# The norm of a graph layer from a quadratic form in place of squares, and the steps written out

## The chip, the core and the metric

The kernel runs on one core of a Trainium2 chip. The core has five engines with one instruction queue each, worked off in order: TensorE (PE; its weight loads are shown apart as PEld), VectorE (DVE), ScalarE (ACT), GpSimd (POOL) and SyncE (SP), which here only issues DMAs. Engines meet by semaphores. The metric is the device time of one execution in microseconds.

## The reference, cut to what matters

Two residual blocks on x of 32 graphs of 256 nodes with 128 features. The first is a dense graph layer, the second a mixture of experts whose gates come from attention over 524288 edges. The change touches the first alone:

```python
def _rmsnorm(h, w, eps=RMS_EPS):
    var = jnp.mean(jnp.square(h), axis=-1, keepdims=True)
    return h * jax.lax.rsqrt(var + eps) * w
neighbor_sum = jnp.einsum('bnm,bmd->bnd', adjacency, x)
agg = epsilon * x + neighbor_sum                      # x: layer norm of the input
h = jnp.einsum('bnd,dh->bnh', agg, W1) + b1           # 128 -> 512
h = jax.nn.silu(_rmsnorm(h, rms_weight))
out = jnp.einsum('bnh,hd->bnd', h, W2) + b2           # 512 -> 128
...
x = x + _L0_gnn_ref(_layernorm(x, axis=-1), adj, ...)
x = x + _L0_ffn_ref(_layernorm(x, axis=-1), ..., edge_index)
```

## The kernel before

The program has four stretches. Up to about 86 us VectorE sorts the edges' keys. Then comes the **graph phase**, which the change is about: the dense layer, one graph a step. Behind it TensorE and ScalarE run the experts, VectorE builds the lists of edges that every node owns, and GpSimd gathers the table rows of these edges, 384 indirect DMAs one after the other (line 564). The last stretch weighs and adds.

The graph phase is software pipelined: `step(i, p)` exists for TensorE, VectorE, ScalarE and SyncE, and in it an engine works on several graphs at once (`on(i, lag)` says which). The order in `step` is the order on the engine. On TensorE a step has, with the letters used below:

- T: four transposes of the adjacency of graph i into `bank_T` (line 609)
- TB: the table row of graph i-5 (line 620)
- H: h of graph i-1, four products of W1 with the 256 columns of `aggT` (line 627)
- A: the aggregated rows of graph i, transposed, two products of 256 columns (line 635)
- O: the output product of graph i-3, a bias (line 643) and eight products of 128 columns (line 646)
- R: the root of the norm of graph i-2, spread over the partitions (line 655)
- X: two transposes of graph i-4 (line 662)
- Q: the sums of squares of graph i-1, eight products with one column of ones (line 670)

An fp32 product appears in the trace as two weight loads and two matmuls.

VectorE in a step: `adjT` (adds epsilon to T, line 1221), the variances (1226 to 1233), a Newton iteration for three reciprocal roots at once with other work between its links (1190 to 1196), the two layer norms (1274, 1280), x1 (residual, needs O, 1287), u (four operations: h plus bias times the spread root, needs ScalarE's copy `rb` of R, 1293), and the statistics of x1. ScalarE: four squares of h with the bias (864), the copy `aggT` of A (869), `rb` (875), two copies of X (880, 881), four SiLU operations on u (887).

Beside that, steps 0 to 13 carry work for the lists: VectorE sorts (`sort_found`), and ScalarE does eight sign counts a step (`count_above`, line 844), 16 more ahead of step -2. In step 14 the result goes to GpSimd, which starts 128 window gathers (line 548). VectorE starts the lists behind the phase when these gathers and the stores of the table are done.

Steps -2 to 15 and 30 to 36 are written out; 16 to 29 run in a hardware loop with two steps in a turn (SyncE's loop runs from 6):

```python
def piped(eng, step, loop_from=LOOP_FROM):
    for i in range(FIRST, loop_from):
        step(i, i % 2)
    with eng.Fori(loop_from // 2, LOOP_TO // 2) as j:
        step(2 * j, 0)
        step(2 * j + 1, 1)
    for i in range(LOOP_TO, END):
        step(i, i % 2)
```

## Time and profile before

| | |
|---|---|
| median of 3 runs | 1101.46 us (1101.27 to 1101.98) |
| span of the profiled execution, first to last instruction | 1099.2 us |
| PE busy | 789.6 us (72%) |
| DVE busy | 885.9 us (81%) |
| ACT busy | 464.1 us (42%) |
| POOL busy | 579.7 us (53%) |

The shares are means over stretches with different limits, so they do not say what a step waits for. The views used below are the instructions of a line with their first and last start, the table of waits, busy time by stretch with the granted TensorE clock (1.00 is the upper level), and the instructions in order of time.

### The profile page before, as it was taken

How to read it: one execution, taken by the hardware profiler on the slowest of the kernel's cores; microseconds unless marked ns; L12 is line 12 of the kernel's file. 1: busy time of each engine (PE TensorE's matmuls, PEld its weight loads, DVE VectorE, ACT ScalarE, POOL GpSimd, SP SyncE). 2: the span in 40 equal slices, each digit the busy share in tenths (PEclk: the TensorE clock that was granted, in tenths of full speed). 3: DMA queues.
4: the chain of work that ended last, by engine and by line, in shares of the span. 5: the costliest groups of instructions: out<-in, count | busy, mean ns of one | idle time of the engine just before them, and what ended most of it. 6: DMA issues, size and time to landing. Idle time of an engine off the chain costs nothing. (4 is left out here: it accounts for less than half of the span.)

```text
span 1099.2 us, 17145 instructions
## 1 busy us (share of the span) xinstructions
PE 789.6 (72%) x4928; PEld 658.6 (60%) x4928; DVE 885.9 (81%) x2992; ACT 464.1 (42%) x1163; POOL 579.7 (53%) x529
## 2 busy tenths in 40 slices
PE   0002899999999988969999999999996203334323
PEld 0001788888888976857888888888885202121123
DVE  7999799977888877999699950488887788988388
ACT  1006899984555544534555555100001212525223
POOL 2000000007777761067777777888888777787400
PEclk9999788889999987988999999755555555665656
DMA  8000111112223112121222220000000112335401
GB/s 251 14 0 15 39 32 47 47 39 52 50 50 65 32 10 28 57 67 48 72 81 67 86 67 9 8 7 7 7 6 9 36 20 56 105 95 152 111 19 39
DMA packets 72785, 55.03 MB, mean 50 GB/s; under 512 B 32534, under 2 KB 65433, under 8 KB 72732
## 3 DMA queue, kind: packets, MB, share of 16 engines
q1 hardware_dynamic: 56204, 48.72, 13.8%
q0 software_dynamic: 16384, 5.54, 5.7%
q8 instruction: 18, 0.29, 0.1%
q14 instruction: 35, 0.29, 0.1%
q10 hardware_dynamic: 144, 0.20, 0.0%
HBM read 36.65 MB, written 17.76 MB: 49 GB/s over the span
## 5 line engine op out<-in xcount | busy, mean ns | idle before, releaser
L564 POOL DMA_INDIRECT sb_arena<-table,sb_arena x384 | 444.6, 1158 | 169.3 <-issue 116.7
L548 POOL DMA_INDIRECT sb_late<-lists,sb_window_at x128 | 128.1, 1001 | 281.7 <-DMA lists<-sb_arena 240.0
L728 PE MATMUL ps_four<-sb_late 128*128 128x64 bf16 x1064 | 136.8, 301 | 4.3 <-DVE sb_late L1374 1.3
L1372 DVE TENSOR_TENSOR sb_late<-sb_far_lo,sb_iota_lo 128x1792 bf16<-128x1792 bf16 x76 | 83.0, 1093 | 68.9 <-PE ps_four L728 65.9
L728 PEld LDWEIGHTS ps_four<-sb_late 128*128 128x128 bf16 x1064 | 122.5, 143 | 18.5 <-DVE sb_late L1374 16.1
L701 PE MATMUL ps_four<-sb_we,sb_arena 128*128 128x128 f32 x1024 | 132.0, 282 | 0.0
L701 PEld LDWEIGHTS ps_four<-sb_we,sb_arena 128*128 128x128 f32 x1024 | 119.8, 192 | 14.7 <-issue 14.7
L693 PE MATMUL ps_H<-sb_x2nT,sb_we 128*128 (+1 forms) x512 | 124.6, 388 | 0.0
L919 ACT ACTIVATE sb_arena<-ps_H,sb_be_c 128x256 f32<-128x256 f32 x256 | 107.2, 471 | 30.4 <-PE ps_H L693 28.5
L693 PEld LDWEIGHTS ps_H<-sb_x2nT,sb_we 128*128 128x128 f32 x512 | 95.1, 196 | 11.0
L844 ACT ACTIVATE sb_arena<-sb_arena,sb_owner_mid 128x368 f32<-128x368 f32 x128 | 77.0, 602 | 52.7 <-DVE sb_arena L1112 49.8
L627 PE MATMUL ps_H<-sb_arena,sb_w 128*128 128x256 f32 x256 | 90.8, 517 | 1.1 <-DVE sb_arena L1293 1.0
L635 PE MATMUL ps_four<-sb_arena 128*128 128x256 f32 x128 | 35.8, 404 | 74.6 <-DVE sb_var L1226 74.6
L635 PEld LDWEIGHTS ps_four<-sb_arena 128*128 128x128 f32 x128 | 27.6, 221 | 81.9 <-DVE sb_arena L1280 75.4
L627 PEld LDWEIGHTS ps_H<-sb_arena,sb_w 128*128 128x128 f32 x256 | 63.2, 259 | 13.1 <-issue 1.6
L646 PE MATMUL ps_four<-sb_w,sb_arena 128*128 128x128 f32 x512 | 69.0, 290 | 0.0
L1293 DVE SCALAR_TENSOR_TENSOR sb_arena<-ps_H,sb_b_c,sb_arena 128x256 f32<-128x256 f32 x128 | 53.1, 477 | 16.7 <-ACT sb_arena L875 16.1
L646 PEld LDWEIGHTS ps_four<-sb_w,sb_arena 128*128 128x128 f32 x512 | 62.8, 200 | 3.9 <-issue 0.2
L887 ACT ACTIVATE sb_arena<-sb_arena,sb_rms_c 128x256 f32<-128x256 f32 x128 | 54.5, 498 | 24.0 <-DVE sb_arena L1293 23.9
L956 ACT ACT_TABLE_LOAD x1 | 1.3, 1283 | 148.2 <-PE ps_four L772 148.2
L670 PEld LDWEIGHTS ps_four<-sb_ones,sb_arena 128*128 128x128 f32 x512 | 61.3, 196 | 3.1 <-ACT sb_arena L864 3.0
L670 PE MATMUL ps_four<-sb_ones,sb_arena 128*128 128x1 f32 x512 | 60.8, 248 | 2.6 <-ACT sb_arena L869 2.6
(263 smaller groups left out, 1432.1 us busy)
## 6 DMA issues: line engine op xcount, KB each, us to landing
outputs<-sb_arena SPq DMA_DIRECT2D x24, 512.0 KB, 2.7
sb_arena<-outputs SPq DMA_DIRECT2D x12, 1024.0 KB, 6.8
sb_arena<-in_adj SPq DMA_DIRECT2D x32, 256.0 KB
sb_arena<-table,sb_arena POOLq DMA_INDIRECT x384, 2.8
sb_x2nT<-in_L_ffn_edge_index SPq DMA_DIRECT2D x8, 512.0 KB, 7.6
sb_xs<-in_x SPq DMA_DIRECT2D x32, 128.0 KB, 2.3
out_x<-sb_xs SPq DMA_DIRECT2D x12, 256.0 KB, 2.6
sb_late<-lists,sb_window_at POOLq DMA_INDIRECT x128
```

Source lines behind the costliest of these rows:

```text
L548: pool.indirect_dma_start(bk.bitcast(i32)[:, p * WINDOW:(p + 1) * WINDOW], None, lists, bass.IndirectOffsetOnAxis(ap=window_at[:, p:p + 1] ...
L564: pool.indirect_dma_start(rows[:, g, c, o, :], None, table[0:M, :], bass.IndirectOffsetOnAxis(ap=idxT[:, at:at + 1], axis=0), bounds_check ...
L627: last = nc.tensor.matmul(ps_H[:, q, c, :], w1[:, c * P:(c + 1) * P], aggT[:, q, :], start=True, stop=True)
L635: last = nc.tensor.matmul(ps_A, xn[:, p, mt, :], adjT[:, p, mt, :], start=(mt == 0), stop=(mt == 1))
L646: last = nc.tensor.matmul(ps_O[:, nt, :], ss[:, q, c, nt * P:(nt + 1) * P], w2[:, c, :], start=False, stop=(nt == 1 and c == HC - 1))
L670: last = nc.tensor.matmul(ps_Q[:, u:u + 1], sq[:, q, c, u * P:(u + 1) * P], ones[:, 0:1], start=(c == 0), stop=(c == HC - 1))
L693: last = nc.tensor.matmul(halfH[e][:, c * GROUP:(c + 1) * GROUP], we1[:, e, c * P:(c + 1) * P], x2nT[:, bass.ds(g * GROUP, GROUP)], start= ...
L701: last = nc.tensor.matmul(obank[k][:, (j // 2) * D:(j // 2 + 1) * D], hh[1 - p][:, j, k * P:(k + 1) * P], we2[:, j, :], start=False, stop= ...
L728: last = nc.tensor.matmul(ps_F, hot_lo[k][:, :, c], hot_hi[k][:, :, c], start=(first and c == 0), stop=(end and c == FB - 1))
L844: nc.scalar.activation(sign_out, owner, ACT.Sign, bias=owner_mid[:, o:o + 1], scale=2.0, accum_out=above[:, o:o + 1]).then_inc(s["above_co ...
L919: last = nc.scalar.activation(hh[p][:, 2 * e + c, :], halfH[e][:, c * GROUP:(c + 1) * GROUP], ACT.Gelu, bias=be1_c[:, 2 * e + c:2 * e + c ...
L1372: V.tensor_tensor(hot_lo[k], far_lo[:, bass.ds(b * FB, FB)].unsqueeze(1).to_broadcast([P, P, FB]), iota_lo[:, :, :], ALU.is_equal)
```

## The change

h of a node is W1^T a + b1, with a its aggregated row. So the sum of the squares of h is a^T (W1 W1^T) a + 2 a^T W1 b1 + b1^T b1. The change makes `gram` = W1 W1^T and the two other terms (`cross`) once, ahead of the steps. In a step TensorE multiplies `gram` with `aggT` (Y, line 641 of the changed kernel), VectorE adds the cross term and multiplies by `aggT` (`form`, line 1303), and Q is one product with a column of ones per half. The mean becomes a sum: the factor goes into `rms_c`. ScalarE's squares go. All steps are written out; there is no loop.

```diff
-        def piped(eng, step, loop_from=LOOP_FROM):
-
-            for i in range(FIRST, loop_from):
-                step(i, i % 2)
-            with eng.Fori(loop_from // 2, LOOP_TO // 2) as j:
-                step(2 * j, 0)
-                step(2 * j + 1, 1)
-            for i in range(LOOP_TO, END):
+        def piped(step):
+
+            for i in range(FIRST, END):
                 step(i, i % 2)
...
                 if on(i, 0):
                     pe.wait_ge(adj_loaded[p], 16 * half(i, p) + 16)
                     some(pe, s["adjT_ready"], i)
+                    some(pe, s["form_ready"], i - 1)
...
+                if on(i, 1):
+                    pe.wait_ge(s["aggT_ready"], i)
+                    some(pe, s["adjT_ready"], i + 1)
+                    nc.tensor.matmul(ps_Y, gram[:, :], aggT[:, q, :], start=True, stop=True).then_inc(s["y_in_psum"], 1)
...
                 if on(i, 1):
-                    pe.wait_ge(s["sq_ready"], i)
+                    pe.wait_ge(s["form_ready"], i)
                     some(pe, s["ms_ready"], i + 3, None)
                     some(pe, s["aggT_ready"], i + 1)
                     for u in range(2):
-                        for c in range(HC):
-                            last = nc.tensor.matmul(ps_Q[:, u:u + 1], sq[:, q, c, u * P:(u + 1) * P], ones[:, 0:1],
-                                                    start=(c == 0), stop=(c == HC - 1))
+                        last = nc.tensor.matmul(ps_Q[:, u:u + 1], form[:, q, u * P:(u + 1) * P], ones[:, 0:1], start=True, stop=True)
                     last.then_inc(s["ss_in_psum"], 1)
...
+            for c in range(HC):
+                last = nc.tensor.transpose(bank_T[:, c * P:(c + 1) * P], w1[:, c * P:(c + 1) * P], ident[:, :])
+            last.then_inc(s["w1T_in_psum"], 1)
+            pe.wait_ge(s["w1T_ready"], 1)
+            for c in range(HC):
+                nc.tensor.matmul(bank_A[:, 0:D], w1T[:, c, :], w1T[:, c, :], start=(c == 0), stop=(c == HC - 1))
+            for c in range(HC):
+                nc.tensor.matmul(bank_A[:, D:D + 1], w1T[:, c, :], b1_c[:, c:c + 1], start=(c == 0), stop=(c == HC - 1))
+            for c in range(HC):
+                last = nc.tensor.matmul(bank_A[:, D + 1:D + 2], b1_c[:, c:c + 1].to_broadcast([P, P]), b1_c[:, c:c + 1],
+                                        start=(c == 0), stop=(c == HC - 1))
+            last.then_inc(s["gram_in_psum"], 1)
+            pe.wait_ge(s["gram_ready"], 1)
             pe.wait_ge(s["iotas"], 6)
-            piped(pe, step, COUNT_STEPS + 2)
+            piped(step)
...
-                if on(i, 1):
-                    act.wait_ge(s["h_in_psum"], i)
-                    some(act, s["ss_in_psum"], i - 2)
-                    for c in range(HC):
-                        last = nc.scalar.activation(sq[:, q, c, :], ps_H[:, q, c, :], ACT.Square, bias=b1_c[:, c:c + 1])
-                    last.then_inc(s["sq_ready"], 1)
                 if on(i, 0):
                     act.wait_ge(s["aggT_in_psum"], i + 1)
                     some(act, s["h_in_psum"], i - 1)
+                    some(act, s["form_ready"], i - 1)
                     nc.scalar.activation(aggT[:, p, :], ps_A, ACT.Identity).then_inc(s["aggT_ready"], 1)
...
-            piped(act, step, COUNT_STEPS + 2)
+            act.wait_ge(s["w1T_in_psum"], 1)
+            nc.scalar.activation(w1T, bank_T[:, :].rearrange("p (c d) -> p c d", c=HC), ACT.Identity).then_inc(s["w1T_ready"], 1)
+            piped(step)
...
             link1(V.memset(var[:, :], 1.0))
+            link1(V.tensor_scalar(rms_c[:, :], rms_c[:, :], math.sqrt(H), None, ALU.mult))
+            dve.wait_ge(s["gram_in_psum"], 1)
+            V.tensor_copy(gram[:, :], bank_A[:, 0:D])
+            V.tensor_scalar(cross[:, 0:1], bank_A[:, D:D + 1], 2.0, None, ALU.mult)
+            link1(V.tensor_scalar(cross[:, 1:2], bank_A[:, D + 1:D + 2], H * RMS_EPS, None, ALU.add))
+            V.tensor_copy(signal[:, :], cross[:, 0:1]).then_inc(s["gram_ready"], 1)
             V.memset(ones_rows[:, :], 1.0)
...
-                    last = V.tensor_scalar(var[:, 2:4], ps_Q, 1.0 / H, RMS_EPS, ALU.mult, ALU.add)
+                    last = V.tensor_scalar(var[:, 2:4], ps_Q, cross[:, 1:2], H * RMS_EPS, ALU.add, ALU.max)
...
+                if on(i, 1):
+                    dve.wait_ge(s["y_in_psum"], i)
+                    dve.wait_ge(s["aggT_ready"], i)
+                    V.scalar_tensor_tensor(form[:, q, :], ps_Y, cross[:, 0:1], aggT[:, q, :], ALU.add, ALU.mult).then_inc(s["form_ready"], 1)
                 while sort_n[0] < sort_to:
                     sort_found()
```

What stands in a row, in two places. First ScalarE ahead of the steps: its 16 sign counts (line 844 before, 859 now) and what follows. Before:

```order
L844 ACTIVATE sb_arena,sb_above<-sb_arena,sb_owner_mid 128x368 [waits iotas,owners_ready]
L844 ACTIVATE sb_arena,sb_above<-sb_arena,sb_owner_mid 128x368 [waits above_counted] x15
L869 ACTIVATE sb_arena<-ps_four 128x256 [waits aggT_in_psum,pool_const,weights]
L844 ACTIVATE sb_arena,sb_above<-sb_arena,sb_owner_mid 128x368 [waits above_counted] x8
L864 ACTIVATE sb_arena<-ps_H,sb_b_c 128x256 [waits h_in_psum]
```

Now:

```order
L859 ACTIVATE sb_arena,sb_above<-sb_arena,sb_owner_mid 128x368 [waits iotas,owners_ready]
L859 ACTIVATE sb_arena,sb_above<-sb_arena,sb_owner_mid 128x368 [waits above_counted] x15
L909 ACTIVATE sb_arena<-ps_four 128x512 [waits w1T_in_psum,pool_const,weights]
L879 ACTIVATE sb_arena<-ps_four 128x256 [waits aggT_in_psum]
L859 ACTIVATE sb_arena,sb_above<-sb_arena,sb_owner_mid 128x368 [waits above_counted] x8
```

The copy of the transposed W1 (line 909) stands behind the 16 counts and ahead of the first `aggT` (869, now 879); the squares (864) are gone. VectorE, on the same stretch, now:

```order
L1159 MEMSET sb_var 128x6
L1160 TENSOR_SCALAR sb_rms_c<-sb_rms_c 128x4 [waits setup_chain]
L1162 COPY sb_gram<-ps_four 128x128 [waits gram_in_psum,setup_chain]
L1163 TENSOR_SCALAR sb_cross<-ps_four 128x1
L1164 TENSOR_SCALAR sb_cross<-ps_four 128x1
L1165 COPY sb_signal<-sb_cross 128x1 [waits setup_chain]
L1166 MEMSET sb_ones_rows 3x128
```

Before, the memset of the ones (line 1148, now 1166) came right behind that of `var`; the wait for `gram_in_psum` now stands between.

Second, one plain step on TensorE from A to Q. Before:

```order
L635 MATMUL ps_four<-sb_arena 128x256
L643 MATMUL ps_four<-sb_b_parts,sb_ones_rows 128x256 [waits tb_ready,b2_ready,x1_ready,s_ready]
L646 MATMUL ps_four<-sb_w,sb_arena 128x128 x8
L655 MATMUL ps_four<-sb_ident,sb_root 128x128 [waits rb_ready,x2nT_ready,root_ready]
L662 MATMUL ps_four<-sb_ident,sb_arena 128x128 [waits x2nT_ready,x2n_ready]
L670 MATMUL ps_four<-sb_ones,sb_arena 128x1 [waits aggT_ready,ms_ready,sq_ready]
L670 MATMUL ps_four<-sb_ones,sb_arena 128x1 x7
```

Now:

```order
L635 MATMUL ps_four<-sb_arena 128x256
L641 MATMUL ps_four<-sb_arena,sb_gram 128x256 [waits adjT_ready,aggT_ready]
L647 MATMUL ps_four<-sb_b_parts,sb_ones_rows 128x256 [waits tb_ready,b2_ready,x1_ready,s_ready]
L650 MATMUL ps_four<-sb_w,sb_arena 128x128 x8
L659 MATMUL ps_four<-sb_ident,sb_root 128x128 [waits rb_ready,x2nT_ready,root_ready]
L666 MATMUL ps_four<-sb_ident,sb_arena 128x128 [waits x2nT_ready,x2n_ready]
L673 MATMUL ps_four<-sb_ones,sb_arena 128x1 [waits aggT_ready,ms_ready,form_ready]
L673 MATMUL ps_four<-sb_ones,sb_arena 128x1
```

Y (641) stands between A and the bias of O; Q has two products in place of eight and waits for `form`.

## Rows read from the trace of the kernel before

**Rows 1.** Instructions of a line (min/median/max ns, first and last start); total waits.

```profile
L564 POOL DMA_INDIRECT sb_arena<-table,sb_arena x384: 996/1000/3107, 470.2 to 1030.5; - x192
...
L548 POOL DMA_INDIRECT sb_late<-lists,sb_window_at x128: 996/1000/1173, 247.8 to 416.6; - x128
...
ACT sb_iota_lo L992 <- DMA sb_arena<-table,sb_arena: 12.5, 1, 12.5
```

**Rows 2.** In order of time (start us, us, what), VectorE, end of the graph phase.

```profile
422.87 0.21 DVE L1241 COPY sb_arena<-ps_four 128x48 f32<-128x48 f32 x1 [2.52 <-PE ps_four L620]
...
424.95 1.61 DVE L1318 SCALAR_TENSOR_TENSOR sb_late<-sb_late,sb_owner_low 128x768 f32<-128x768 f32 x2 [1.88 <-DMA table<-sb_arena]
```

**Rows 3.** Busy us by stretch: PE, PEld, DVE, ACT, POOL, granted clock, DMA.

```profile
142.74:234.76 92.02, 90.22 (x532) 77.17 (x531) 82.95 (x383) 85.19 (x253) 0.00 (x0) 0.83 0.15 42
184.50:187.30 2.80, 2.80 (x7) 2.22 (x7) 2.73 (x20) 2.73 (x9) 0.00 (x0) 0.50 0.07 9
282.64:292.45 9.81, 9.81 (x63) 8.55 (x61) 7.27 (x35) 4.49 (x12) 7.37 (x9) 0.83 0.25 47
258.06:393.71 135.65, 135.63 (x945) 120.86 (x943) 113.60 (x534) 71.76 (x192) 103.99 (x105) 0.96 0.25 48
```

**Rows 4.** In order of time, TensorE's weight loads in one plain steady step.

```profile
377.72 1.60 PEld L627 LDWEIGHTS ps_H<-sb_arena,sb_w 128*128 128x128 f32 x8
379.49 0.73 PEld L635 LDWEIGHTS ps_four<-sb_arena 128*128 128x128 f32 x4 [0.17 <-issue]
380.55 0.09 PEld L643 LDWEIGHTS ps_four<-sb_b_parts,sb_ones_rows 3*128 3x128 bf16 x1 [0.33 <-issue]
...
382.54 0.53 PEld L655 LDWEIGHTS ps_four<-sb_ident,sb_root 128*128 128x128 f32 x4
...
383.20 1.87 PEld L670 LDWEIGHTS ps_four<-sb_ones,sb_arena 128*128 128x128 f32 x16
384.91 0.51 PEld L609 LDWEIGHTS ps_four<-sb_ident,sb_arena 128*128 128x128 f32 x4
385.38 0.53 PEld L620 LDWEIGHTS ps_four<-sb_wcat,sb_arena 128*128 128x128 f32 x4
385.83 1.60 PEld L627 LDWEIGHTS ps_H<-sb_arena,sb_w 128*128 128x128 f32 x8
```

**Rows 5.** In order of time, ScalarE and VectorE in steady steps.

```profile
293.45 0.69 DVE L1221 TENSOR_TENSOR sb_arena<-ps_four,sb_epsI 128x512 f32<-128x512 f32 x1 [0.26 <-issue]
...
379.76 1.57 ACT L864 ACTIVATE sb_arena<-ps_H,sb_b_c 128x256 f32<-128x256 f32 x4 [0.49 <-PE ps_H L627]
...
383.56 0.38 ACT L875 ACTIVATE sb_arena<-ps_four 128x256 f32<-128x256 f32 x1 [1.96 <-PE ps_four L655]
...
383.98 1.66 DVE L1293 SCALAR_TENSOR_TENSOR sb_arena<-ps_H,sb_b_c,sb_arena 128x256 f32<-128x256 f32 x4 [0.71 <-ACT sb_arena L875]
```

**Rows 6.** In order of time, counting steps: H, u, TB.

```profile
184.27 2.98 PEld L627 LDWEIGHTS ps_H<-sb_arena,sb_w 128*128 128x128 f32 x8
...
192.19 1.66 DVE L1293 SCALAR_TENSOR_TENSOR sb_arena<-ps_H,sb_b_c,sb_arena 128x256 f32<-128x256 f32 x4 [0.61 <-ACT sb_arena L875]
...
194.09 0.52 PEld L620 LDWEIGHTS ps_four<-sb_wcat,sb_arena 128*128 128x128 f32 x4 [0.47 <-ACT sb_x2nT L881]
```

**Rows 7.** In order of time, the start of the graph phase.

```profile
86.06 0.60 ACT L844 ACTIVATE sb_arena<-sb_arena,sb_owner_mid 128x368 f32<-128x368 f32 x1 [49.79 <-DVE sb_arena L1112]
...
88.09 0.17 DVE L1148 MEMSET sb_ones_rows<- 3x128 bf16 x1
...
97.47 0.19 ACT L844 ACTIVATION_READ_ACCUMULATOR sb_arena<-sb_arena,sb_owner_mid 128x1 f32 x1
...
99.41 1.35 PEld L635 LDWEIGHTS ps_four<-sb_arena 128*128 128x128 f32 x4 [73.43 <-DVE sb_arena L1280]
```

**Rows 8.** Prices: sixteen one-column passes at half rate; a 128x512 copy out of PSUM.

```profile
109.50 3.49 PEld L670 LDWEIGHTS ps_four<-sb_ones,sb_arena 128*128 128x128 f32 x16 [2.98 <-ACT sb_arena L864]
...
L906 ACT ACTIVATE sb_arena<-ps_four x48: 597/597/599, 432.4 to 636.3; 128x512 f32<-128x512 f32 x48
```

More of the change, by code:

```diff
@@ L19 @@
+import math
 from contextlib import ExitStack
@@ L95, in build @@
         w1 = sb("w1", [P, H])
+        gram = sb("gram", [P, D])
+        cross = sb("cross", [P, 2])
         b1_c = sb("b1_c", [P, HC])
@@ L162, in build @@
         aggT = take([2, NODES])
-        sq = take([2, HC, NODES])
+        form = take([2, NODES])
         rb = take([NODES])
@@ L171, in build @@
         tb = take([2, 2, ROW])
+        w1T = ss[:, 0, 0:2, :].rearrange("p a n -> p (a n)").rearrange("p (c d) -> p c d", c=HC)
         take = region(0)
@@ L295, in build @@
         ps_T = bank_T[:, :].rearrange("p (m n) -> p m n", m=2)
-        ps_A, ps_Q = bank_A[:, 0:NODES], bank_A[:, NODES:NODES + 2]
+        ps_A, ps_Q, ps_Y = bank_A[:, 0:NODES], bank_A[:, NODES:NODES + 2], bank_T[:, 0:NODES]
         ps_O = bank_O[:, 0:2 * D].rearrange("p (u d) -> p u d", u=2)
@@ L318, in build @@
                  "xn_ready", "adjT_in_psum", "adjT_ready", "aggT_in_psum", "aggT_ready", "h_in_psum",
-                 "sq_ready", "ss_in_psum", "u_ready", "s_ready", "o_in_psum", "x1_ready", "x2n_ready",
+                 "w1T_in_psum", "w1T_ready", "gram_in_psum", "gram_ready", "y_in_psum", "form_ready", "ss_in_psum", "u_ready", "s_ready", "o_in_psum", "x1_ready", "x2n_ready",
                  "x2nT_in_psum", "x2nT_ready", "tb_in_psum", "tb_ready", "weights", "const_a", "wcat_ready",
@@ L346, in build @@
         IDX_AFTER = ((1, 3, 0), (3, 4, 1), (4, 6, 2), (6, GROUPS // 2, None))
-        FIRST, LOOP_FROM, LOOP_TO, END = -2, 6, GRAPHS - 2, GRAPHS + 5
+        FIRST, END = -2, GRAPHS + 5
         COUNTED_BEFORE, COUNT_STEPS = 16, 14
@@ L446, in step @@
                     sp.dma_start(tab_t[bass.ds(i - 5, 1), :, :, :][0], tb[:, q, :, :]).then_inc(tb_stored[q], 16)
-            piped(sp, step)
+            piped(step)
             for p in range(2):
@@ L896, in step @@
                     nc.scalar.activation(window_at[:, :], windows_bank, ACT.Identity, scale=0.5).then_inc(s["windows_ready"], 1)
-            piped(act, step, COUNT_STEPS + 2)
+            act.wait_ge(s["w1T_in_psum"], 1)
+            nc.scalar.activation(w1T, bank_T[:, :].rearrange("p (c d) -> p c d", c=HC), ACT.Identity).then_inc(s["w1T_ready"], 1)
+            piped(step)
             obank = [bank_T[:, :], bank_A[:, :]]
@@ L1298, in step @@
                     mean_var("ln2", i - 2, tiles(i - 3), st2, mv2[:, q, :, :])
-            piped(dve, step, COUNT_STEPS + 2)
+            piped(step)
             def slink(ins):
```

## The prediction

> **What bounds the kernel now.** I read the end first, then went back. The last work waits for the rows that GpSimd gathers one indirect DMA at a time: 384 of them from 470.2 to 1030.5 us, and ScalarE sits 12.5 us for the last ones [rows 1]. So the end moves with the start of those gathers. They need the owner lists, and VectorE begins these at 424.95 us, released by the table rows of the last graph, whose VectorE copy is at 422.87 [rows 2]. The other thing that VectorE waits for there, the 128 window gathers, is issued from 247.8 to 416.6 us [rows 1], after step 14 of the same graph phase. So whatever the graph phase (88 to 425 us) gains or loses up to step 14 moves both, and what it gains after step 14 is worth about 7 us at most (417.6 against 424.95), while a loss counts in full. The graph phase is the stage to read.
>
> In its steady part (258.06 to 393.71, from the end of u in step 15 to that in step 31: 16 steps, 135.65 us, TensorE shown busy 135.63) the engine that looks full is TensorE [rows 3]. The order of events says otherwise. In one plain step [rows 4, 5] H begins at 377.72, A at 379.49, the bias and O from 380.55, R 382.54, then ScalarE's rb 383.56 and VectorE's u, 383.98 to 385.64, after 0.71 us of waiting for rb. The next H, which needs u, starts 0.19 us later, at 385.83. That is a ring, H, A, O, R, rb, u, H, of 8.11 us. Q (1.87 us), T and TB stand on TensorE between R and the next H, while ScalarE and VectorE are in rb and u: they fill TensorE, but only the last 0.1 us of them is late. The squares (1.57 us of ScalarE from 379.76) are beside the ring too: ScalarE then idles 1.96 us before rb.
>
> In the counting steps (3 to 14) the ring is 10.22 us (nine of them in 92.02 [rows 3]): TB waits 0.47 us for ScalarE's copy, held up by two sign counts, and H runs at half rate, 2.98 us against 1.60 [rows 4, 6]. The granted clock there is 0.83 on average, and 0.50 (1.2 GHz in place of 2.4) while H runs; in the steady part it is 0.96 [rows 3].
>
> **The start.** W1 W1^T is made ahead of step -2. TensorE transposes W1 early, but ScalarE copies the transposes only behind its first 16 sign counts, which start when VectorE has the owners (86.06) and end at 97.66 [rows 7]. VectorE stands at its wait for the matrix from about 88.1, and everything behind it is queued there: the ones, both bias splits, the first layer norms and every step. Worked out: 97.66 + 0.60 for a 128x512 copy out of PSUM [rows 8] + 0.1 = 98.4. Then 4 products of 128 columns, 4 for the cross term, 4 for the constant, each in two passes as the fp32 groups of rows 4 show: 24 passes. At half rate 16 such passes took 3.49 us [rows 8], so 24 take 5.2; at full rate 1.87 for 16 [rows 4], so 2.8. No matmul runs in the 73.43 us before A of graph 0, and that group's first passes are slow [rows 7], so I take the slow price: 103.6. Then 0.3 to VectorE and four small copies, 0.75 by the 0.13 to 0.2 us that its small operations take: 104.7 against 88.09 before [rows 7]. **Start: +16.5 us, bounds 14.2 and 17.** ScalarE idles in that time and can count no further, since the other counts stand inside the steps. Nothing covers this.
>
> **The steps.** Removed: four squares (1.57 us of ScalarE) and 16 passes of Q that become 4 (1.87 to 0.47 us of TensorE). Both lie beside the ring, so by themselves they shorten it by no more than the 0.1 us by which H is late. Added on TensorE: one product Y with a 128x256 moving side, between A and O, thus inside the ring. A has two such products in 0.73 us and H four in 1.60 [rows 4]: 0.40 us. Added on VectorE: one operation over PSUM, 128x256, like the four of u, which take 1.66 together: 0.42 to 0.48 us [rows 5]. It stands ahead of x1 and u, in a stretch where VectorE waits 0.71 us (steady) or 0.61 us (counting) for rb [rows 5, 6], and rb itself is 0.40 later: hidden, with 0.6 us to spare. If that cover were gone it would cost its 0.45 us in each of 28 steps. Added waits: Q on TensorE now waits for this operation, and T, TB and H are queued behind Q. It ends about 0.5 us after R, Q and T take 1.0 and TB 0.5, and H must wait for u anyway, 3.1 us after R.
>
> Steady: 8.11 + 0.40 - 0.10 = 8.41 us for a step at full rate. Three of the 16 contain a half-rate stretch and take 9.81, such as 282.64 to 292.45 (clock 0.83; the others end at 326.83 and 361.17) [rows 3]; I keep the three and their 1.70 us: 16 x 8.41 + 5.1 = 139.7 against 135.65, **+4.0**. Bounds: no half-rate stretch 134.6 (-1.1), six 144.8 (+9.1).
>
> Counting: with half rate in each step 10.22 + 0.40 = 10.62. Without it the ring would be about 9.1, but then VectorE is the limit: its 10.22 less the 0.61 of waiting plus 0.45 is 10.06. So a step is between 10.06 and 10.62, a change of -0.16 to +0.40, and with a changed length the half-rate stretch no longer falls on H each time. I take 10.3, nearer to the lower end, since a step that is not slowed cannot be under 10.06: 12 x 0.08 = **+1.0**, bounds -2 and +5. Steps 15 and 32 add 0.4 and 0.1: **+0.5**.
>
> Written-out steps: the loop's turn shows in VectorE's idling ahead of adjT in each second step, 0.26 us [rows 5], and A waits for adjT: nothing, or 0.2 us in each of seven turns, a gain of 1.4 at most, inside the bounds. SyncE's loop goes too; its next loads wait for T, which keeps its place. The extra wait of ScalarE's copy aggT is for the form of the step before, long done. Behind the phase nothing changes, so experts, gathers and end move as a block.
>
> **Sum.** 16.5 + 4.0 + 1.0 + 0.5 = 22.0 us on the span of 1099.2: 1121.2, and with the 2.3 us by which the median of the runs (1101.46) is over the span 1123.5; I say 1123. The steps before 14 shift the window gathers by about 17.5 and the rest by 22, so the handover stays with the graph phase.
>
> **The rivals.**
> *TensorE's total is the bound after all* (the other side). For it: it is busy 135.63 of 135.65 us. Then each of 28 steps loses 1.87 - 0.47 - 0.40 = 1.0 us, -28 + 16.5 = -11.5: 1090. It decides from 0.6 us a step. Against: H starts 0.1 to 0.2 us behind u, and VectorE's own work (8.11 - 0.71 + 0.45 = 7.85, and 10.06) allows no 0.6 in the counting steps. Chance 0.03.
> *The cheap end*: the matrix at full rate, Y hidden and no half-rate stretch left: 14.2 - 2 - 1.1 = +11, 1113. Chance 0.13.
> *VectorE becomes the bound*: the new operation adds its 0.45 in 28 steps on top, 12.6: 1136. Against it the 0.71 and 0.61 us of waiting. Chance 0.07.
> *The clock*: TensorE, with less to do between R and H, now really stands still there, and the half rate comes in each step: 16 x (8.41 + 1.70) = 161.8 in place of 135.65 and 12 x 0.40, so 16.5 + 26.1 + 4.8 + 0.5 = +48: 1149. For it: in each counting step the lower level comes right behind the stretch of R, X, Q, T and TB. Against: TensorE was shown busy in that stretch too, so the sixteen one-column matmuls did not hold the clock, and their loss should not drop it. Chance 0.08. [...]
> *The change doing less than it says*: the squares and six of the eight products of Q are gone from the order of instructions, and the steps are written out; no chance of its own.
>
> **How the numbers follow.** The forecast has 0.69. The range, 1112 to 1134, takes in the forecast with its bounds (start 14.2 to 17, counting -2 to +5, steady -1 to +9, not all at their ends at once) and the cheap end; the clock, VectorE's bound and the other side are left out, 0.18. Faster by over 0.2% (about what a measurement of this kernel can tell from no change) is the first rival, 0.03; within it 0.01; slower 0.96.
>
> **What would show it.** The start is right if VectorE idles some 15 us ahead of the copy into gram, ScalarE's copy of the transposes starts at about 97.7, and A of graph 0 is near 116 in place of 99.41. The ring is right if steady steps are near 8.4 us, with H within 0.1 us of u, Y between A and O at 0.4 us, and VectorE still waiting for rb. It is wrong if VectorE no longer waits for rb, if Q waits for form until H is late, or if the granted clock of the steps moves. If the phase ends 22 us late and the run does not, the end was not bound by the gathers.

## The result, and the profile after

The changed kernel takes 1117.1 us (median of four runs), the one before 1101.7 beside it: 1.0144 times as long, 95% interval 1.0123 to 1.0164. The forecast was 1123, the range 1112 to 1134. The profiled execution of the changed kernel has a span of 1115.6 us against 1099.2. Differences below that come from a profile are between these two executions, unless another is named; each kernel was profiled once.

The start, in order of time (start us, us, what, and in brackets the idle time of the engine before it and what ended that), for ScalarE, TensorE's weight loads and VectorE:

```profile
97.56 0.58 ACT L909 ACTIVATE sb_arena<-ps_four 128x512 f32<-128x512 f32 x1
...
98.19 1.78 PEld L687 LDWEIGHTS ps_four<-sb_arena 128*128 128x128 f32 x8 [73.46 <-ACT sb_arena L909]
99.85 1.83 PEld L689 LDWEIGHTS ps_four<-sb_b_c,sb_arena 128*128 128x128 f32 x8
101.56 1.83 PEld L691 LDWEIGHTS ps_four<-sb_b_c 128*128 128x128 f32 x8
...
103.58 0.29 DVE L1162 COPY sb_gram<-ps_four 128x128 f32<-128x128 f32 x1 [15.37 <-PE ps_four L691]
...
104.15 0.17 DVE L1166 MEMSET sb_ones_rows<- 3x128 bf16 x1
...
115.35 1.35 PEld L635 LDWEIGHTS ps_four<-sb_arena 128*128 128x128 f32 x4 [10.39 <-DVE sb_arena L1298]
```

ScalarE's copy comes right behind the sixteenth sign count, the 24 passes of TensorE take 98.19 to 103.39 = 5.2 us, and VectorE stands idle for 15.37 us. The memset that stood at 88.09 [rows 7] is at 104.15: **16.06 us late**. A of graph 0 follows, 99.41 to 115.35.

The steady part (from the end of u in step 15 to its end in step 31) and the counting steps 3 to 14, busy us of PE, PEld, DVE, ACT, POOL, then the granted clock, DMA share and GB/s:

```profile
137.41:261.51 124.10, 106.29 (x582) 88.13 (x582) 112.79 (x506) 95.26 (x279) 0.00 (x0) 0.88 0.15 40
273.91:409.00 135.09, 121.08 (x780) 103.37 (x780) 117.09 (x550) 48.40 (x128) 103.60 (x104) 1.00 0.25 49
```

Beside [rows 3]: sixteen steady steps take 135.09 us where they took 135.65, although TensorE is shown busy for 14.6 us less. The clock is 1.00 in place of 0.96. Of the three steps of 9.81 us none is left; all sixteen lie between 8.42 and 8.53. One of them, in order of time, TensorE's weight loads, and VectorE ahead and behind:

```profile
305.95 1.66 DVE L1315 SCALAR_TENSOR_TENSOR sb_arena<-ps_H,sb_b_c,sb_arena 128x256 f32<-128x256 f32 x4 [0.71 <-ACT sb_arena L885]
...
307.73 1.59 PEld L627 LDWEIGHTS ps_H<-sb_arena,sb_w 128*128 128x128 f32 x8 [0.68 <-issue]
309.35 0.84 PEld L635 LDWEIGHTS ps_four<-sb_arena 128*128 128x128 f32 x4
310.21 0.41 PEld L641 LDWEIGHTS ps_four<-sb_arena,sb_gram 128*128 128x128 f32 x2
310.95 0.09 PEld L647 LDWEIGHTS ps_four<-sb_b_parts,sb_ones_rows 3*128 3x128 bf16 x1 [0.33 <-issue]
...
312.90 0.48 DVE L1303 SCALAR_TENSOR_TENSOR sb_arena<-ps_four,sb_cross,sb_arena 128x256 f32<-128x256 f32 x1
...
312.94 0.53 PEld L659 LDWEIGHTS ps_four<-sb_ident,sb_root 128*128 128x128 f32 x4
...
316.15 1.59 PEld L627 LDWEIGHTS ps_H<-sb_arena,sb_w 128*128 128x128 f32 x8 [0.69 <-issue]
```

This is the ring of [rows 4, 5] with Y in it: u ends at 307.61, H 0.12 us later, A, Y for 0.41, O, R 5.21 us behind H (4.82 before). VectorE's form takes 0.48 us, and VectorE still waits 0.71 us for rb. From H to H it is 8.42 us.

The way to the end (a line's instructions with their first and last start; one instruction in order of time; a total wait):

```profile
L547 POOL DMA_INDIRECT sb_late<-lists,sb_window_at x128: 992/997/1170, 264.4 to 433.0; - x128
...
440.60 1.02 DVE L1340 SCALAR_TENSOR_TENSOR sb_late<-sb_late,sb_owner_low 128x768 f32<-128x768 f32 x1 [1.82 <-DMA table<-sb_arena]
...
L563 POOL DMA_INDIRECT sb_arena<-table,sb_arena x384: 991/997/3107, 485.9 to 1047.4; - x192
...
ACT sb_iota_lo L1004: 13.3, 1
```

The lists begin 15.65 us late, released by the table's last rows as before [rows 2], the gathers 15.7, the end 16.4. So the sum as measured is: start, up to the memset, +16.06; from there to the end of u in step 2, -1.30; steps 3 to 14, +1.76; step 15, -0.67; steps 16 to 31, -0.56; steps 32 and 33 and the handover, +0.36; behind it +0.77.

### The profile page after: what moved, and what is told of

It is laid out like the page before. It is cut to its first block and busy times, and to the rows that moved or that the text cites. A ratio compares the mean times of both kernels' runs of the same rounds, so it can differ in the third digit from the quotient of the medians.

```text
span 1115.6 us, 15948 instructions
## 1 busy us (share of the span) xinstructions
PE 765.8 (69%) x4636; PEld 628.1 (56%) x4636; DVE 897.1 (80%) x3029; ACT 419.0 (38%) x1036; POOL 580.8 (52%) x529
## 5 line engine op out<-in xcount | busy, mean ns | idle before, releaser
L743 PEld LDWEIGHTS ps_four<-sb_late 128*128 128x128 bf16 x1064 | 122.4, 143 | 18.5 <-DVE sb_late L1396 16.9
L627 PE MATMUL ps_H<-sb_arena,sb_w 128*128 128x256 f32 x256 | 79.3, 464 | 12.5 <-DVE sb_arena L1315 12.5
L627 PEld LDWEIGHTS ps_H<-sb_arena,sb_w 128*128 128x128 f32 x256 | 56.5, 232 | 23.1 <-issue 14.1
L1099 DVE MATCH_REPLACE8 sb_arena<-sb_late,sb_arena 128x128 f32<-128x128 f32 x224 | 59.2, 276 | 0.0
L918 ACT ACTIVATE sb_arena<-ps_four 128x512 f32<-128x512 f32 x48 | 28.7, 597 | 70.8 <-PE ps_four L716 70.8
L1094 DVE MAX8 sb_late<-sb_arena 128x8 f32<-128x128 f32 x224 | 48.9, 281 | 1.9
```

The costliest lines, as they stand in the source:

```text
L627: last = nc.tensor.matmul(ps_H[:, q, c, :], w1[:, c * P:(c + 1) * P], aggT[:, q, :], start=True, stop=True)
L743: last = nc.tensor.matmul(ps_F, hot_lo[k][:, :, c], hot_hi[k][:, :, c], start=(first and c == 0), stop=(end and c == FB - 1))
L1099: V.match_replace(x_, o[:, 8 * n:8 * n + 8], x_, 0.0).then_inc(s["sorted_"], 1)
```

## The experiments

**The copy ahead of the counts.**

```diff
+            act.wait_ge(s["w1T_in_psum"], 1)
+            nc.scalar.activation(w1T, bank_T[:, :].rearrange("p (c d) -> p c d", c=HC), ACT.Identity).then_inc(s["w1T_ready"], 1)
             act.wait_ge(s["owners_ready"], 1)
...
-            act.wait_ge(s["w1T_in_psum"], 1)
-            nc.scalar.activation(w1T, bank_T[:, :].rearrange("p (c d) -> p c d", c=HC), ACT.Identity).then_inc(s["w1T_ready"], 1)
             piped(step)
```

> The changed kernel with one edit: ScalarE's copy of the transposed W1 stands ahead of its first sixteen sign counts, so that the matrix is made while VectorE still sorts. Nothing is left out. Theory (the late copy is the whole start term, and everything behind it moves as a block): VectorE's memset of the ones rows comes back from 104.15 to 88.8 us, since only the four small copies (0.75 us) are left there; of the 16.06 us some 15.3 go, and the time is 1117.1 - 15.3 = 1101.8. Rival 1 (the start is hidden by the window gathers or by the load of inputs, and the steps carry the loss): the memset moves, the end does not, 1115 to 1117. Rival 2 (the 1.3 us that steps 0 to 2 gave back are there only because the start was late, since loads and counts were done by then): they go again, 1103.1.

Measured: 1101.0 us, 0.9989 of the kernel before (0.9973 to 1.0004). In order of time:

```profile
36.18 0.58 ACT L852 ACTIVATE sb_arena<-ps_four 128x512 f32<-128x512 f32 x1
...
88.83 0.17 DVE L1166 MEMSET sb_ones_rows<- 3x128 bf16 x1
```

The copy is done 61 us earlier, the memset stands at 88.83, and the end follows. The whole loss was the place of one copy on ScalarE's queue; with it out of the way the quadratic form neither gains nor loses anything that can be measured. Rival 1 falls. For rival 2 nothing speaks: u of step 2 ends at 122.51 (122.65 before) although the memset is 0.74 us later, so 0.88 us are given back without a late start. But the last experiments show a scatter of 1.76 us in this stretch, so it is not excluded.

**The start alone**, put into the kernel before.

```diff
+            for c in range(HC):
+                last = nc.tensor.transpose(bank_T[:, c * P:(c + 1) * P], w1[:, c * P:(c + 1) * P], ident[:, :])
+            last.then_inc(s["w1T_in_psum"], 1)
+            pe.wait_ge(s["w1T_ready"], 1)
+            for c in range(HC):
+                nc.tensor.matmul(bank_A[:, 0:D], w1T[:, c, :], w1T[:, c, :], start=(c == 0), stop=(c == HC - 1))
...
+            pe.wait_ge(s["gram_ready"], 1)
             pe.wait_ge(s["iotas"], 6)
             piped(pe, step, COUNT_STEPS + 2)
...
+            act.wait_ge(s["w1T_in_psum"], 1)
+            nc.scalar.activation(w1T, bank_T[:, :].rearrange("p (c d) -> p c d", c=HC), ACT.Identity).then_inc(s["w1T_ready"], 1)
             piped(act, step, COUNT_STEPS + 2)
...
             link1(V.memset(var[:, :], 1.0))
+            link1(V.tensor_scalar(rms_c[:, :], rms_c[:, :], 1.0, None, ALU.mult))
+            dve.wait_ge(s["gram_in_psum"], 1)
+            V.tensor_copy(gram[:, :], bank_A[:, 0:D])
...
+            V.tensor_copy(signal[:, :], cross[:, 0:1]).then_inc(s["gram_ready"], 1)
```

> The kernel before with the start of the change alone: W1 is transposed, ScalarE copies it behind its sixteen counts, the matrix and the two sums are made and copied, and nothing uses them; squares, column sums and the loop stay as before. Theory (the start alone carries the difference): VectorE's memset at 104.1 in place of 88.09, the end of the span 16.1 us later, 1117.8. Rival on steps 0 to 2: if their 1.3 us come from the late start rather than from the missing squares, u of step 2 ends 14.8 and not 16.1 later than before, and the time is 1116.5. Rival of the prediction (the start is hidden): 1101.5. The steady steps stay at 135.7 us, three of them at 9.8.

Measured: 1117.2 us, 1.0137 (1.0104 to 1.0171); the memset at 104.14. That is the whole difference of the changed kernel, so all that the change does inside the steps sums to about nothing. u of step 2 ends 14.45 us later, not 16.1, with the squares in place: 1.6 us are given back here too, so the 1.3 us of the changed kernel do not need the squares to be gone. Its steady part is that of the kernel before, with three steps of 9.81:

```profile
272.81:408.46 135.65, 135.60 (x945) 120.90 (x943) 113.46 (x534) 71.69 (x192) 103.92 (x105) 0.96 0.25 48
```

**The kernel before, written out.**

```diff
-            for i in range(FIRST, loop_from):
-                step(i, i % 2)
-            with eng.Fori(loop_from // 2, LOOP_TO // 2) as j:
-                step(2 * j, 0)
-                step(2 * j + 1, 1)
-            for i in range(LOOP_TO, END):
+            for i in range(FIRST, END):
                 step(i, i % 2)
```

> The kernel before with its steps written out and nothing else changed. It asks what took away the three steps of 9.8 us with half the clock. Theory A (they belong to the turn of the hardware loop, in which TensorE stands a little longer ahead of R): all sixteen steady steps take 8.11, 135.65 falls to about 130.5, and the time to 1096.5. Theory B (they belong to the squares or to the eight one-column products of Q, which the change removed): steps and time stay, 135.7 and 1101.5. Theory C (without the turn TensorE has even less idle time): more steps at half rate, up to 16 x 1.4 more, 1105 to 1120.

Measured: 1099.7 us, 0.9963 (0.9943 to 0.9982).

```profile
260.50:391.55 131.05, 130.99 (x945) 118.95 (x943) 110.48 (x535) 71.70 (x192) 100.44 (x101) 0.99 0.26 50
391.55:400.32 8.77, 8.61 (x51) 7.18 (x51) 5.69 (x28) 4.21 (x11) 4.33 (x5) 0.81 0.10 8
```

Steps 16 to 31 (the first line) lose 4.60 us. Fourteen of them take 8.07, one 8.35 and one 9.68: two of the three half-rate stretches are gone from them, and so are the turns of 8.2 to 8.4. But step 32 (the second line) takes 8.77 us at a clock of 0.81, where the kernel before has:

```profile
393.71:400.84 7.13, 6.97 (x51) 6.29 (x51) 5.57 (x27) 4.21 (x11) 3.01 (x4) 1.00 0.08 6
```

A half-rate stretch stands there now, and by the end of that step the gain is 2.96 us. So theory A holds in part: half-rate stretches are left without any loop. The profiled execution is the longest of twelve; its steps 3 to 14 took 124.41 us (122.34 before), and its span is 1100.6.

**Y twice.**

```diff
+                    nc.tensor.matmul(ps_Y, gram[:, :], aggT[:, q, :], start=True, stop=True)
                     nc.tensor.matmul(ps_Y, gram[:, :], aggT[:, q, :], start=True, stop=True).then_inc(s["y_in_psum"], 1)
```

> The changed kernel with the product Y issued twice into the same place, the second as before. Nothing is left out. Theory (Y lies on the ring of each steady step, and VectorE's 0.71 us of waiting for rb only grows): each of steps 16 to 32 takes 0.39 us more, 8.43 to 8.82, in all 6.6; in steps 3 to 15, where VectorE's own work is the bound of about half, 0 to 4; so 1123.7 to 1128. Rival (Y is beside the ring and VectorE's new operation of 0.48 us carries the price): no change, 1117. Rival (the clock: the longer work lets the half rate come back): three or more steps near 10 us, above 1128.

Measured: 1122.5 us, 1.0179 (1.0145 to 1.0212), 5.4 over the changed kernel. Each steady step takes 8.86 (0.43 more; the theory said 0.39):

```profile
274.08:415.91 141.83, 127.77 (x812) 109.65 (x812) 117.42 (x550) 48.39 (x128) 106.46 (x107) 1.00 0.24 47
```

Steps 3 to 14 got no longer (122.31 us). Y is on the ring in the steady steps, at full price, and the clock stayed at 1.00.

**The loop kept**, in the changed kernel.

```diff
-            piped(step)
+            piped(pe, step, COUNT_STEPS + 2)
```

(and so for the other three engines, with the loop of the kernel before in `piped`)

> The changed kernel with the hardware loops of before (steps 16 to 29 on TensorE, ScalarE and VectorE, 6 to 29 on SyncE); nothing else differs. Theory (the turn of the loop sets off the half-rate stretches, as the kernel before with its steps written out had 131.05 us in steps 16 to 31 in place of 135.65): steps at the loop's turn 0.2 us longer, and two or three steps near 9.8 again: 135.09 + 7 x 0.2 + 3 x 1.4 = 140.7, and 1122.7. Rival (the eight one-column products of Q and the squares were needed for it, and these are gone): 135.1 to 136.5, 1117 to 1118.5.

Measured: 1118.5 us, 1.0139 (1.0091 to 1.0187).

```profile
274.62:410.98 136.36, 124.14 (x780) 103.76 (x780) 119.91 (x551) 48.41 (x128) 104.64 (x105) 1.00 0.25 48
410.98:420.12 9.14, 7.80 (x41) 6.37 (x41) 5.94 (x28) 2.64 (x7) 4.67 (x5) 0.81 0.09 6
```

For steps 16 to 31 the theory falls: with the loop, but with four passes of Q in place of sixteen and without squares, no half-rate step comes back, and the turns cost 1.3 us in all. Behind the loop it does not fall altogether: step 32 takes 9.14 us at a clock of 0.81, where the changed kernel has 7.56 at 1.00.

**Q padded** to sixteen passes.

```diff
+                        for extra in range(HC - 1):
+                            nc.tensor.matmul(bank_A[:, NODES + 2 + u:NODES + 3 + u], form[:, q, u * P:(u + 1) * P], ones[:, 0:1], start=True, stop=True)
                         last = nc.tensor.matmul(ps_Q[:, u:u + 1], form[:, q, u * P:(u + 1) * P], ones[:, 0:1], start=True, stop=True)
```

> The changed kernel with six extra one-column products in Q, of the same form and into columns that nothing reads, so that Q is again eight passes; nothing is left out. It asks whether the one-column products bring the half rate. Theory (the loop's turn brings it, not they): TensorE's 0.47 us of waiting ahead of TB and 0.61 ahead of H take up the 0.7 us, steps stay at 8.43, and the time at 1115 to 1117.5. Rival (they do): three or more of steps 16 to 31 near 9.8, 1120 or slower.

Measured: 1120.4 us (a single run).

```profile
276.89:413.05 136.16, 136.14 (x977) 123.79 (x975) 117.32 (x551) 48.39 (x128) 104.48 (x105) 1.00 0.26 49
```

No half-rate step; the steps take 8.50, 0.07 more. (Of the 3.3 us of time, 2.96 are there before the steps counted here: u of step 2 ends at 140.37 in place of 137.41.) TensorE is shown busy 136.14 of 136.16 us here at full clock, where the kernel before was shown busy 135.63 of 135.65 at 0.96 [rows 3].

**Loop and padding together**, that is both of the edits above.

> The changed kernel with both the hardware loops of before and six extra one-column products in Q (into columns that nothing reads); nothing is left out. Alone, the loops left the clock of steps 16 to 31 at 1.00 (136.36 us), and so did the padding (136.16 us, TensorE shown busy in 136.14). Theory (the half rate needs both, the turn of the loop and a TensorE without slack): two or three of steps 16 to 31 near 9.8, the stretch 140 to 142, the time 1125 to 1128. Rival (it needs the squares too, that is the longer wait of Q for ScalarE in the kernel before): no such step, 137 to 138.5, 1121 to 1123.

Measured: 1127.3 us (a single run).

```profile
278.87:420.25 141.38, 140.25 (x977) 124.70 (x975) 120.53 (x550) 48.40 (x128) 106.11 (x107) 0.99 0.24 46
```

One step of 10.57 us, the others 8.5 to 9.0. Between the two expectations: the loop and a Q of sixteen passes bring one half-rate step back, not three. The cases side by side, steps 16 to 31, and step 32 with its clock:

| kernel | loop | passes of Q | squares | us | half-rate steps | clock | step 32 |
|---|---|---|---|---|---|---|---|
| before (and with the start alone) | yes | 16 | yes | 135.65 | 3 | 0.96 | 7.13 at 1.00 |
| before, written out | no | 16 | yes | 131.05 | 1 | 0.99 | 8.77 at 0.81 |
| changed, loop kept | yes | 4 | no | 136.36 | 0 | 1.00 | 9.14 at 0.81 |
| changed | no | 4 | no | 135.09 | 0 | 1.00 | 7.56 at 1.00 |
| changed, Q padded | no | 16 | no | 136.16 | 0 | 1.00 | 7.56 at 1.00 |
| changed, loop and padding | yes | 16 | no | 141.38 | 1 | 0.99 | 7.56 at 1.00 |

In steps 16 to 32 that makes three half-rate steps before, two with the steps written out, one with the new work in the loop, and none with both. So each of the change's two parts takes some away, and only the two together take all. The three are no accident of one profile: the loop with squares shows three steps of 9.81 us in steps 16 to 31 in all five of its profiles (before, with the start alone, and in the three runs with the gathers moved below), though not always the same three. Every other row rests on one profile. The padded kernel has none without a loop where the kernel before, written out, has two; so something beside the loop and the passes of Q may have a share. Whether it is the squares, for which Q waited before, was not tried apart.

**Y and the form beside the ring**, with the early copy. Y goes behind TB, the form behind the square root and ahead of x2n; R, which writes the same bank, waits for the form.

```diff
-        ps_A, ps_Q, ps_Y = bank_A[:, 0:NODES], bank_A[:, NODES:NODES + 2], bank_T[:, 0:NODES]
+        ps_A, ps_Q, ps_Y = bank_A[:, 0:NODES], bank_A[:, NODES:NODES + 2], ps_four[:, 3, NODES:2 * NODES]
...
+                if on(i, 1):
+                    pe.wait_ge(s["aggT_ready"], i)
+                    some(pe, s["x2nT_ready"], i - 4)
+                    some(pe, s["rb_ready"], i - 2)
+                    some(pe, s["form_ready"], i - 1)
+                    nc.tensor.matmul(ps_Y, gram[:, :], aggT[:, q, :], start=True, stop=True).then_inc(s["y_in_psum"], 1)
...
                     some(pe, s["x2nT_ready"], i - 4)
+                    some(pe, s["form_ready"], i)
...
+                if on(i, 1):
+                    dve.wait_ge(s["y_in_psum"], i)
+                    dve.wait_ge(s["aggT_ready"], i)
+                    V.scalar_tensor_tensor(form[:, q, :], ps_Y, cross[:, 0:1], aggT[:, q, :], ALU.add, ALU.mult).then_inc(s["form_ready"], 1)
                 if on(i, 4):
                     if peeled:
                         some(dve, s["x2nT_in_psum"], i - 5)
```

> The changed kernel with the early copy of W1 transposed, and with Y and the quadratic form moved off the ring: Y goes into the bank of R and X and stands on TensorE behind TB and ahead of H, where TensorE waits for u; the form stands on VectorE right behind the square root's chain, ahead of x2n; R waits for it. Nothing is left out. Theory (Y costs its 0.36 us a step only because it stands between A and O): steps 16 to 31 take 8.07 in place of 8.43, 17 x 0.36 = 6.1 less, and the time 1101.0 - 6.1 = 1094.9, or 1095.5 if the window gathers, 5.6 us ahead of the handover, become the bound; the counting steps may give 0 to 4 more. Rival 1 (R now waits for VectorE's form, or VectorE is the bound): 8.4 or more a step, 1101 or slower. Rival 2 (with less standing still in front of H the half rate comes back): three steps 1.4 longer, 1099.

Measured: **1091.0 us, 0.9895 of the kernel before (0.9860 to 0.9931)**, the only version here that clearly beats both. In order of time, TensorE's loads and VectorE, then the stretch of steps 16 to 31:

```profile
303.26 0.48 DVE L1293 SCALAR_TENSOR_TENSOR sb_arena<-ps_four,sb_cross,sb_arena 128x256 f32<-128x256 f32 x1
...
303.96 0.52 PEld L661 LDWEIGHTS ps_four<-sb_ident,sb_root 128*128 128x128 f32 x4
...
305.40 1.66 DVE L1317 SCALAR_TENSOR_TENSOR sb_arena<-ps_H,sb_b_c,sb_arena 128x256 f32<-128x256 f32 x4 [0.30 <-ACT sb_arena L889]
...
306.40 0.30 PEld L627 LDWEIGHTS ps_four<-sb_arena,sb_gram 128*128 128x128 f32 x2
307.17 1.16 PEld L632 LDWEIGHTS ps_H<-sb_arena,sb_w 128*128 128x128 f32 x6 [0.46 <-issue]
...
258.55:387.90 129.35, 123.47 (x781) 101.61 (x780) 116.60 (x551) 48.40 (x128) 99.17 (x100) 1.00 0.26 51
```

Y now stands where TensorE waited for u, the form ends ahead of R, and the wait for rb has shrunk to 0.30. Steps 16 to 31 take 129.35, 5.7 less than with Y on the ring (135.07 with the early copy alone). Both rivals fall. The graph phase ends 4.8 us earlier than before. But the span is 10.1 us shorter: the other 5.3 came behind it.

**The same with the late copy**, to see whether those 5.3 us belong to the edit.

> The changed kernel with Y and the form beside the ring, as in the run before, but with the late copy of W1 transposed as the change has it. Nothing is left out. Of the 10.1 us by which that run's span was under the kernel before only 4.8 were there at the end of the graph phase; the other 5.3 came behind it, where the first to the last gather of the table took 540 us in place of 560 to 562 in all other kernels. Theory (those are a matter of where the gathers fall against VectorE's counts, not of the edit): here the stretch behind the phase is 629 to 631 us again as in the others, steps 16 to 31 take 129.4, and the time is 1117.1 - 5.7 = 1111.4. Rival (the edit itself shortens what is behind it): 623 us again, 1106.

Measured: 1107.9 us, 1.0056 (1.0037 to 1.0075). Steps 16 to 31 take 129.53 as expected, but behind the first gather it is 622.3 us again and not 629 to 631: the theory falls, the gain goes with the edit. (The profiled execution is the longest of the ten, 1110.9; its steps 3 to 14 took 127.45 us.) Where it lies shows in GpSimd's gathers while VectorE builds the far counts, in order of time, before and with Y beside:

```profile
751.36 1.72 POOL L564 DMA_INDIRECT sb_arena<-table,sb_arena  x1 [0.30 <-issue]
753.38 1.41 POOL L564 DMA_INDIRECT sb_arena<-table,sb_arena  x1 [0.30 <-issue]
```

```profile
751.20 1.22 POOL L563 DMA_INDIRECT sb_arena<-table,sb_arena  x1 [0.30 <-issue]
752.73 1.23 POOL L563 DMA_INDIRECT sb_arena<-table,sb_arena  x1 [0.31 <-issue]
...
L563 POOL DMA_INDIRECT sb_arena<-table,sb_arena x384: 992/997/3114, 466.1 to 1006.3; - x192
```

A gather that takes 1.0 us alone takes 1.4 to 1.7 beside VectorE's operations in the one kernel and 1.2 to 1.5 in the other, and the 384 take 540 us in place of 560. The Trainium skill, GPSIMD Engine Reference, section "1. Specifications", says that GpSimd shares its SBUF interfaces with VectorE; the longer gathers agree with that, though no run here tells the interface from another cause.

Only 6 of these 20 us reach the end. Before, ScalarE waits 12.5 us for the last gathered rows [rows 1]; with Y beside, the last gather begins at 1006.3, and ScalarE, busy with operations of its own up to 1022, takes the rows without a wait:

```profile
1008.26 14.11 ACT L998 ACTIVATE sb_arena<-sb_arena,sb_gates 128x128 f32<-128x128 f32 x48
...
1022.27 2.19 ACT L1006 ACTIVATE sb_iota_lo<-sb_arena 128x384 f32<-128x384 f32 x2
```

In these two kernels the gathers no longer bound the end.

**The gathers moved**, three runs on the kernel before, with a row of numbers that nothing reads written by GpSimd ahead of the first gather:

```diff
+                if j == 0:
+                    pool.iota(pause[:, :], pattern=[[1, 400]], base=0, channel_multiplier=0, allow_small_or_imprecise_dtypes=True).then_inc(s["paused"], 1)
```

> The kernel before with one row of numbers written by GpSimd (400 elements, about 1.0 us by the 4.6 us of its 1792-element one) ahead of its first gather of the table; nothing reads it and nothing is left out. The two runs with Y beside the ring took 623 us from the first gather to the end, all others 628 to 631; in them TensorE's far counts began 225.85 us behind the first gather, in the others 226.7 to 227.1. Theory (that offset sets how gathers and VectorE's counts fall against each other): counts 225.9 behind the first gather, gathers 540 us from first to last in place of 560, the end some 5 us earlier, 1096 to 1097. Rival (the offset is not what matters): 560 us and 1102 to 1103.

> As the run before, with 200 elements, about 0.5 us: counts 226.4 behind the first gather. If the offset matters as a phase between two patterns, this run lies between them and may fall to either, 540 or 560 us from the first to the last gather, 1096 or 1102; if the offset does not matter, 560 us and 1102.

> The kernel before with the row of numbers ahead of the first gather grown to 1200 elements (about 1.4 us by the 0.47 us that 400 took), since 400 elements moved the first gather by only 0.11 us against the end of the graph phase, and the far counts still began 226.99 us behind it. Nothing reads the row and nothing is left out. Theory (the offset sets how gathers and VectorE's counts fall against each other): counts 225.9 behind the first gather, 540 us from the first to the last gather, and from the first gather to the end 623 us in place of 629. Rival (the offset is not what matters): 560 and 629 us. If the offset stays at 226.9 again, neither is told.

Measured: 400 elements 1100.7 us, 0.9978 (0.9961 to 0.9996); 200 elements 1102.0 (a single run); 1200 elements 1101.8, 1.0001 (0.9981 to 1.0021). The far counts began 226.99, 226.98 and 226.31 us behind the first gather, the gathers took 559.6 to 561.1 us. The offset of 225.85 was never reached, so the theory is neither shown nor excluded. The first of the three is useful otherwise: up to the gathers it is the kernel before, and in its profile u of step 2 ends at 120.89, 1.76 us earlier than in the other profile of the same code. That is the scatter of this stretch. In the third, steps 3 to 14 took 124.24 us where the same code took 122.34.

## Why the prediction was right, and where it was not

**The bound** was read rightly. The handover stayed with the last table rows, the windows' last issue (433.0) ahead of it, and the rest moved nearly as a block (+0.8).

**The start**: 16.06 measured for 16.5 (the terms add up to 16.6), and by the priced steps: the copy at 97.56 (97.66), 24 passes in 5.2 us (5.2). That is 0.217 us a pass, the half-rate price of [rows 8] (3.49 for 16). That these passes ran at half rate is argued from this price alone, as the clock column reads 1.00 for 98.19 to 103.39. Shown to be the whole loss from both sides, by the run that takes it out (1101.0) and the run that puts it alone into the kernel before (1117.2).

**The ring**: 8.42 to 8.43 for 8.41. Y lies on it, as the doubled Y shows (+0.43), and the form is hidden under the wait for rb, which stayed at 0.71.

**The step that failed** is the sentence "I keep the three and their 1.70 us" in the term for the steady steps: predicted 16 x 8.41 + 5.1 = 139.7, measured 135.09, since none of the three came. That term was +4.0 and measured -0.56, and it is 4.6 of the 5.6 us by which the predicted span (1121.2) was too long. The prediction had named the sign: the granted clock of the steps moved, 0.96 to 1.00. What was under the sentence was taken for granted: that half-rate stretches belong to the steps and stay with them. The runs show that each part of the change takes some of them away, and both together all. Writing out the steps was priced at nothing to -1.4, the turns alone. The turns do cost that (1.3 us with the loop kept), but with the half-rate stretches it is worth -4.60 us in steps 16 to 31 of the kernel before, -2.96 up to the end of step 32. So in steps 16 to 31 the change had a gain that paid for Y: 135.65 - 4.60 for the steps, + 16 x 0.36 = 5.76 for Y (8.07 to 8.43), less the 1.61 of the last half-rate step, gives 135.2.

**Counting steps**: +1.76 for +1.0. From step 6 on their times are near the two bounds: the two steps whose H runs at full rate take 9.98, the seven with H at half rate 10.11 (two of them) or 10.64 to 10.66. Steps 3 to 5 took 8.94, 9.92 and 11.84. But the term is smaller than the scatter of this stretch: the same steps with the early copy took 121.98 us, 0.36 less than before, and the code of the kernel before took 122.34 and 124.24 in two profiles. **Steps 15 and 32** gave -0.67 and +0.43 for +0.5 in all. **The first steps**, at which the sum had no term, gave back 1.30, no more than the scatter of 1.76 seen above.

**The rivals.** TensorE's total as the bound, and VectorE as the bound, both fall: steady steps are 8.43, with TensorE waiting for u and VectorE for rb. The clock's rival, half rate in each step, went the other way: TensorE now stands 0.7 us ahead of H in each step and the clock is 1.00. The Trainium skill, TensorE: Matmul & The Clock Gate, section "HAM oscillation — how this bites in real kernels", tells of a kernel whose DMA waits of some 3 to 5 us between groups of matmuls put the engine back to half rate each time. The waits of this stretch, 0.3 to 0.7 us, are far shorter, and here none did so. The cheap end had its clock right, but not its start or its hidden Y.

Open: what sets off the half-rate stretches (neither the loop, nor the passes of Q, nor the busy share alone settles it), and why the gathers run faster in the two kernels with Y beside.

## What to carry to other kernels

A setup step put on an engine's queue behind other work waits for all of that work, and so does every engine that stands at its result: look at where the copy stands in the queue before counting what it saves in the loop; here one copy moved forward was worth 16 us. Removing work from an engine that looks full gains next to nothing when the ring of waits runs past it (twelve passes of Q were worth 0.07 us a step here), and new work costs its full price only if it is put on the ring: the same product in the same engine's idle time was free. Half-rate stretches of TensorE seen before a change need not be there after it: the prediction had both ends as bounds, none and all, but kept the three in its sum, and that was its largest miss. And a stretch that is counted should reach past the last place to which a cost can move: steps 16 to 31 alone hide the half-rate stretch in step 32.

## What the hardware showed that was not expected

TensorE shown busy throughout does not tell its clock: 136.14 of 136.16 us at 1.00 with Q padded, 135.63 of 135.65 at 0.96 before. With TensorE standing still for 0.7 us ahead of each H it stayed at 1.00 too. And one GpSimd gather takes 1.0 us alone and up to 1.7 beside VectorE's operations, which over 384 gathers made two patterns, some 540 and some 560 us, each in kernels whose times differ by 16.9 us or more; what chooses between the two is not shown.
